# Component sums by accumulating transfers, one scalar product moved to GpSimd, h vectors loaded once: a graph layer on one core

## What was changed

Chunk 17, the "ss" product of group 3, leaves VectorE; GpSimd makes it as a thirteenth product, and there are four `G` buffers instead of three. For groups 2 and 3 component 1 is added onto component 0 by a transfer within the on-chip memory that accumulates, issued by GpSimd, instead of a GpSimd add. The h vectors are loaded from memory once instead of twice, and ScalarE makes three copies of them (32 partitions each) instead of one (64 partitions). The sources of groups 1 to 3 are made inside the accumulation of the mixed chunk ahead of them. The places of GpSimd products, sums and copies in the order change with it.

```diff
-SS_SIZES = (2, 2, 2, 2)
+SS_SIZES = (2, 2, 2, 0)
...
-    NB = 3
+    NB = 4
...
-    H_LOADS = 16 * (1 + 2)
+    H_LOADS = 16 * (1 + 1)
...
-    COPIES = 5
+    COPIES = 7
...
-    order_g = ["g", "g", "v", "g", "g", "g", "x", "v", "g", "g", "g", "v", "g", "g", "g", "v", "g"]
-    G_AFTER = [1, 2, 5, 6, 7, 9, 10, 12, 13, 14, 16, 18]
-    V_AFTER = [3, 8, 13, 19]
+    order_g = ["g", "g", "v", "g", "g", "g", "x", "v", "g", "g", "d2", "g", "g", "g", "g", "d3", "g", "g"]
+    DMA_ADDS = [2, 3]
+    G_AFTER = [1, 2, 5, 6, 7, 10, 11, 12, 13, 14, 15, 16, 18]
+    V_AFTER = [3, 8, 15, 18]
     TWO_PARTS = [2, 3]
-    W_AFTER = {2: 11, 3: 18}
-    RIDERS = ["v0", "v1", "v2", "w3"]
+    W_AFTER = {2: 13, 3: 17}
+    RIDERS = ["v0", "v1", "w2", "w3"]
...
-    DOUBLE = {13: [0], 14: [1, 2], 18: [3], 19: [4]}
+    DOUBLE = {11: [0], 12: [1], 13: [2], 14: [3, 4], 17: [5], 18: [6]}
...
-            for b in range(2):
-                sp.dma_start(v_ba[u][V * b:V * b + V, 1:1 + JV, :, :].rearrange("p j c n -> p (j c n)"),
-                             hv_rows[t]).then_inc(h_in[u], 16)
+            sp.dma_start(v_ba[u][0:V, 1:1 + JV, :, :].rearrange("p j c n -> p (j c n)"), hv_rows[t])\
+                .then_inc(h_in[u], 16)
...
+        def add_by_dma(t, k):
+            pool.wait_ge(made, t * NCH + vv_first[k] + 1)
+            pool.sem_inc(passed_pool, 1)
+            pool.dma_start(VP[k % 2][:, 0, :, :], VP[k % 2][:, 1, :, :], accum_op=ALU.add).then_inc(dma_added[k], 16)
...
-                to, frm = v_ba[u][S:128, 1:1 + JV, :, :], v_ba[u][0:S, 1:1 + JV, :, :]
+            if i < 3:
+                to, frm = v_ba[u][V * i + V:V * i + 2 * V, 1:1 + JV, :, :], v_ba[u][0:V, 1:1 + JV, :, :]
...
                 for side in range(2):
                     for c in range(C3):
                         ins = add(2 + c, sum_w[:, k, :], p[:, C3 * side + c, :], side == 0, side == 1)
+                        if next_sources and side == 1 and c == C3 - 1:
+                            ins.then_inc(taken, 1)
+                    if next_sources and side == 1 and not early:
+                        next_sources()
                     if (at_chunk[at], side) in rides:
                         ride(t, u, (at_chunk[at], side))
+                    if next_sources and side == 0 and early:
+                        next_sources()
...
             for n in range(NCH):
-                if n in vv_first[1:]:
-                    sources(t, u, vv_first.index(n), last)
...
+                    if n in odd_at[:-1]:
+                        i = odd_at.index(n) + 1
+                        accumulate(t, at, u, p, lambda: sources(t, u, i, last), not SS_SIZES[i])
```

More of the change, by code:

```diff
@@ L710, in nodes @@
     half_added = sem("half_added")
+    dma_added = [sem(f"dma_added{k}") for k in range(KV)]
     added_v = sem("added_v")
@@ L806, in nodes @@
         assert [m for _, m in done] == list(range(NG if what == "g" else KV))
+    only_dma = DMA_ADDS
+    v_made = {k: i for i, k in enumerate(k for k in range(KV) if k not in only_dma)}
     def last_g(n):
@@ L916, in products @@
             k, j0 = chunks_g[g]
-            pool.wait_ge(s_more_in[k - 1], t * 32 + 32)
+            if k == 0:
+                pool.wait_ge(s_in[u], (t - u) * 16 + 32)
+                by = s_b[u][:, :]
+            else:
+                pool.wait_ge(s_more_in[k - 1], t * 32 + 32)
+                by = s_more[:, k - 1, :]
             if g == 0:
@@ L923, in products @@
                 G[g % NB][:, :, :], s_a[u][:, j0:j0 + JG, :],
-                s_more[:, k - 1, :].unsqueeze(1).broadcast_to((128, JG, T)), ALU.mult).then_inc(made_g, 1)
+                by.unsqueeze(1).broadcast_to((128, JG, T)), ALU.mult).then_inc(made_g, 1)
         def add_components(t, k):
@@ L928, in add_components @@
             pool.wait_ge(made, t * NCH + vv_at[k] + 1)
[L929 to L932, removed]
             nc.gpsimd.tensor_tensor(vp[:, 0, :, :], vp[:, 0, :, :], vp[:, 1, :, :], ALU.add)\
                 .then_inc(half_added, 1)
-            whole = [q for q in range(KV) if q not in TWO_PARTS]
+            whole = [q for q in range(KV) if q not in DMA_ADDS]
             pool.wait_ge(half_added, t * len(whole) + whole.index(k) + 1)
@@ L950, in body @@
                 elif what == "v":
-                    add_components(t, n)
+                    add_components(t, [k for k in range(KV) if k not in only_dma][n])
+                elif what[0] == "d":
+                    add_by_dma(t, int(what[1:]))
                 elif not is0(t):
@@ L974, in double @@
                 act.wait_ge(h_in[u], (t - u) * (H_LOADS // 2) + H_LOADS)
-                to, frm = v_ba[u][S:128, 1:1 + JV, :, :], v_ba[u][0:S, 1:1 + JV, :, :]
+            if i < 3:
+                to, frm = v_ba[u][V * i + V:V * i + 2 * V, 1:1 + JV, :, :], v_ba[u][0:V, 1:1 + JV, :, :]
                 to, frm = (a.rearrange("p j c n -> p (j c n)") for a in (to, frm))
             else:
-                to, frm = s_a[u][S:128, 2 * i - 2:2 * i, :], s_a[u][0:S, 2 * i - 2:2 * i, :]
+                to, frm = s_a[u][S:128, 2 * i - 6:2 * i - 4, :], s_a[u][0:S, 2 * i - 6:2 * i - 4, :]
             nc.scalar.activation(to, frm, ACT.Copy).then_inc(h_ready, 1)
@@ L1126, in _, with accumulate @@
         starts = {g: min(n for n, st in enumerate(plan) if g in groups(st[0])) for g in range(2 + C3)}
-        def accumulate(t, at, u, p):
+        def accumulate(t, at, u, p, next_sources=None, early=False):
             kind, k, c = plan[at]
@@ L1156, in accumulate, with wait_vector_sum @@
                         ins = add(2 + c, sum_w[:, k, :], p[:, C3 * side + c, :], side == 0, side == 1)
+                        if next_sources and side == 1 and c == C3 - 1:
+                            ins.then_inc(taken, 1)
+                    if next_sources and side == 1 and not early:
+                        next_sources()
                     if (at_chunk[at], side) in rides:
                         ride(t, u, (at_chunk[at], side))
-            return ins
+                    if next_sources and side == 0 and early:
+                        next_sources()
+            return ins
+        def wait_vector_sum(t, m):
+            if m in only_dma:
+                pe.wait_ge(dma_added[m], t * 16 + 16)
+            else:
+                pe.wait_ge(added_v, t * len(v_made) + v_made[m] + 1)
         first_ride = min(rides)
@@ L1171, in ride @@
             if piece == 0 and what == "v":
-                pe.wait_ge(added_v, t * KV + m + 1)
+                wait_vector_sum(t, m)
             if piece == 0 and what == "w":
@@ L1216, in body @@
                     pe.wait_ge(made, t * NCH + n + 1)
-                    ins = accumulate(t, at, u, P[p_before[n] % NP])
-                    ins.then_inc(taken, 1)
+                    p = P[p_before[n] % NP]
+                    if n in odd_at[:-1]:
+                        i = odd_at.index(n) + 1
+                        accumulate(t, at, u, p, lambda: sources(t, u, i, last), not SS_SIZES[i])
+                    else:
+                        accumulate(t, at, u, p).then_inc(taken, 1)
                     at += 1
```

## The computation

```
h  = relu(layernorm(x))
# edges: msg from h[dst], edge_attr;  agg = segment_sum(msg, src)
a0, a1 = agg[:, :64], agg[:, 64:].reshape(n, 32, 3)
xs, xv = h[:, :64],   h[:, 64:].reshape(n, 32, 3)
u0 = einsum('nu,nv,uvw->nw', xs, a0, Wu_ss) / 64 + einsum('nui,nvi,uvw->nw', xv, a1, Wu_vv) * c
u1 = (einsum('nu,nvi,uvw->nwi', xs, a1, Wu_sv) + einsum('nui,nv,uvw->nwi', xv, a0, Wu_vs)) * d
u0 += xs @ Lu_s / 8 ;  u1 += einsum('nui,uw->nwi', xv, Lu_v) * e
out = x + h + concat(u0, u1)
```

## Where the time went without the edit

| what | value |
|---|---|
| time, median of 3 | 6038.29 us |
| the profiled execution, its time / its span | 6036.96 us / 6035.0 us |
| busy in the span: TensorE, VectorE, ScalarE, GpSimd | 5622.8, 5546.0, 2639.6, 5547.1 us |
| busy in 1000 us of the node stage (3000 to 4000 us): TensorE, VectorE, ScalarE, GpSimd | 967.1, 995.7, 403.2, 977.2 us |
| the DMA engines in that stretch | 78% busy, 166 GB/s |
| granted TensorE clock in that stretch | 1.00 |
| first sources of one tile to those of the next | 3003.04 to 3046.26 us: 43.2 us |
| one GpSimd product / one add of two components | 2346 / 2341 to 2464 ns |
| issue of `out<-Y` on GpSimd; issue to landing | 0.8 us; 4.4 us (312.5 KB) |

### Profiler output for the unedited kernel

How to read it: one execution, slowest core, us unless ns; L and a number is a source line. 1 busy time by engine, 2 the same in 40 slices (tenths; PEclk the granted TensorE clock), 3 DMA queues, 4 the chain that set the end, 5 groups by cost and what they waited for, 6 DMA issues and landing times.

```text
span 6035.0 us, 125184 instructions
## 1 busy us (share of the span) xinstructions
PE 5622.8 (93%) x41800; PEld 2892.2 (48%) x41800; DVE 5546.0 (92%) x8328; ACT 2639.6 (44%) x4401; POOL 5547.1 (92%) x2729
## 2 busy tenths in 40 slices
PE   4999999999779999999999999999999999999998
PEld 4998898888723333333333333333333333333333
DVE  4877787878679999999999999999999999999998
ACT  3655555555433434343434344444434343434343
POOL 4888888888779999999999999999999999999998
PEclk7999999999989999999999999999999999999999
DMA  8666666666578787878787878787778777777775
GB/s 284 138 122 121 123 125 119 124 124 121 95 165 174 158 173 158 173 158 173 159 172 161 171 161 171 160 171 161 170 161 170 163 170 163 168 165 167 165 166 108
DMA packets 512855, 943.14 MB, mean 156 GB/s; under 512 B 234704, under 2 KB 397888, under 8 KB 494972
## 3 DMA queue, kind: packets, MB, share of 16 engines
q1 hardware_dynamic: 296300, 811.97, 59.5%
q0 software_dynamic: 216400, 129.70, 13.9%
HBM read 745.55 MB, written 226.52 MB: 161 GB/s over the span
## 4 chain that ended last, share of the span: by engine, by line
PE 32%; DVE 26%; issue 12%; ACT 1%; DMA 0%; DVEq 0%; POOL 0%; SPq 0%; ACTq 0%; POOLq 0%
DVE VP L1076 15%; PE U L1150 13%; DVE P L1076 11%; PE ring L1107 6%; PE U L1133 6%; PE U L1182 3%; PE U L1139 2%; ACT ring L998 1%; PE ring L1091 1%; PE ring L1093 1%; DMA v_more<-sum_vectors 0%; DVEq L1054 0%; DVEq L1067 0%; DMA A<-agg 0%; POOL G L922 0%
## 5 line engine op out<-in xcount | busy, mean ns | idle before, releaser
L922 POOL TENSOR_TENSOR G<-s_a,s_more 128x1000 f32<-128x1000 f32 x1200 | 2775.5, 2346 | 31.1 <-DMA s_more<-sum_scalars 31.1
L1076 DVE TENSOR_TENSOR P<-ring,v_ba 128x3000 f32<-128x3000 f32 x800 | 2586.6, 3276 | 18.3 <-PE ring L1107 17.3
L1133 PE MATMUL U<-P,sum_w 128*32 128x500 f32 x9600 | 1454.7, 584 | 122.6 <-DVE P L1076 122.6
L1182 PE MATMUL U<-VP,w_vv 128*32 128x500 f32 x3200 | 1445.9, 584 | 0.3 <-POOL VP L937 0.3
L1076 DVE TENSOR_TENSOR VP<-ring,v_ba 128x2000 f32<-128x2000 f32 (+1 forms) x800 | 1335.8, 1712 | 54.9 <-ACT ring L998 54.9
L1150 PE MATMUL U<-G,w_ss 128*32 128x500 f32 x9600 | 1249.8, 588 | 6.2
L998 ACT ACTIVATE ring<-v_more 128x1000 f32<-128x1000 f32 x600 | 477.8, 796 | 1306.7 <-DVE P L1076 1253.0
L359 POOL DMA_INDIRECT agg<-total,to_i x400 | 812.1, 2030 | 187.8 <-issue 129.3
L1133 PEld LDWEIGHTS U<-P,sum_w 128*32 128x32 f32 x9600 | 364.9, 109 | 927.1 <-issue 489.7
L1107 PE MATMUL ring<-s_a,w_u 64*128 64x500 f32 x1600 | 778.0, 606 | 33.5 <-DVE VP L1076 20.6
L643 PE MATMUL acc<-msg,same 125*125 125x164 f32 x3200 | 782.2, 398 | 1.0 <-ACT total L565 0.9
(11 more groups left out here) (80 smaller groups left out, 7432.3 us busy)
## 6 DMA issues: line engine op xcount, KB each, us to landing
v_more<-sum_vectors SPq DMA_DIRECT2D x400, 562.5 KB, 11.5
s_a<-h_scalars SPq DMA_DIRECT2D x100, 1000.0 KB, 10.9
v_ba<-h_vectors SPq DMA_DIRECT2D x200, 375.0 KB, 6.1
v_ba<-sum_vectors SPq DMA_DIRECT2D x400, 187.5 KB, 5.3
s_more<-sum_scalars SPq DMA_DIRECT2D x600, 125.0 KB, 6.9
sum_vectors<-st SPq DMA_DIRECT2D x600, 62.5 KB, 1.7
agg<-zeros POOLq DMA_DIRECT2D x25, 1262.5 KB, 36.7
xn<-x SPq DMA_DIRECT2D x100, 312.5 KB
```

The lines of the kernel that those rows point to most:

```text
L922: nc.gpsimd.tensor_tensor(G[g % NB][:, :, :], s_a[u][:, j0:j0 + JG, :], s_more[:, k - 1, :].unsqueeze(1).broadcast_to((128, JG, T)), ALU.m ...
L1076: nc.vector.tensor_tensor(out, banks(n).unsqueeze(2).broadcast_to((128, end - first, repeats, T)), b, ALU.mult).then_inc(made, 1)
L1133: return nc.tensor.matmul(to, w, moving, start=(at == starts[g] and begin), stop=(at == stops[g] and end))
L1182: ins = nc.tensor.matmul(to, w[:, V * half:V * half + V], moving, start=(n == first_ride and not half), stop=(n == last_ride))
```

## Measured

The edit cost 9.6% of the run time.

| | before | after |
|---|---|---|
| time, median of 4 | 6037.8 us | 6671.74 us (6578.13 to 6690.6) |
| profiled execution, its time / its span | 6036.96 / 6035.0 us | 6687.54 / 6685.9 us |
| ratio to before | | 1.0959, 95% interval 1.0918 to 1.1 |
| busy of 1000 us in the node stage: TensorE, VectorE, ScalarE, GpSimd | 967.1, 995.7, 403.2, 977.2 | 917.3, 865.1, 450.2, 852.4 |
| DMA engines in that stretch | 78% | 75% |

A forecast was written before the change was run, and what follows sets the result against it. VectorE was taken to set the pace, GpSimd nearly as full: 43.2 - 1.1 + 0.5 + 0.45 + 0.4 = 43.45 us a tile, 43.55 with the transfers. A hundred tiles add about 30 us, the start 5: 6070 us, between 5985 and 6135.

The forecast's parts named there:

- some more for the two 500 KB accumulating transfers, since the DMA engines are already 78% busy: Node stage, each tile: the two transfers on already busy DMA engines lift a tile from 43.45 to 43.55 us.
- 0.5 us of idle time at chunk 12 and 0.45 us at chunk 15, for fills that stand behind the copies: ScalarE's three copies delay the fills of chunks 12 and 15, so VectorE idles 0.5 and 0.45 us a tile.
- GpSimd, put at about 42.3 us a tile, would not bind: GpSimd gains one product and two transfer issues, loses two adds: about 42.3 us a tile, under the 43.55 forecast.
- VectorE sheds 1.1 us a tile, and 0.4 us come back at the sources: VectorE loses one scalar product, about 1.1 us; TensorE's extra accumulation costs it 0.3 us, late last-group sources 0.1 us.

## Review

### Why the prediction was wrong

**Main cause of the measured outcome.** The loss of 634 us comes from the accumulating transfers, about 390 us, of which the second lands too late, and from the three copies on ScalarE, about 300 us. With the product buffers apart (a tile's last GpSimd product and the next tile's first no longer share one) and one copy, the kernel takes 6389 us with the transfers and 6001 us without: 388 us. With three copies it is 6707 against 6302 us: 405 us. The copies cost 6302 - 6001 = 301 us without the transfers and 6707 - 6389 = 318 us with them. 388 + 301 us on top of the 6001 us, which is 37 us under the kernel before, gives 6690 us; the changed kernel took 6672 us (6578 to 6690).

Both prices hold a part that is not the wait itself but the lower clock that TensorE was granted behind some waits. In the profiled execution of the changed kernel 56 of 98 tiles take 51 to 52 us and the others 46.5 to 50. In one of the long tiles the accumulation and the sources behind the transfer took 5.5 us at a clock of 0.50, in one of the short ones 2.9 us at 1.00, with landings of 12.8 and 12.9 us. In the kernel with one copy and the buffers apart, where the transfers cost 388 us, TensorE's matmuls stand 223.5 us waiting for them. The rest goes with the lower clock behind such waits and with fills that wait for later loads; no run separates the two.

**Direction.** Slower was forecast, with 6070 us and at most 6135 us. The direction held; the size was wrong by a factor of twenty: 634 us, not 32. Three sums of the forecast are slightly off, and none matters here: its terms give GpSimd 42.45 us a tile, not 42.3, VectorE alone 42.1, not 42.15, and a hundred tiles at 43.55 us add 35 us, not 30.

**The step that failed: "some more for the two 500 KB accumulating transfers, since the DMA engines are already 78% busy", put at 0.1 us a tile.** They cost 3.9 us a tile. The 78% is a mean over the tile. Where the second transfer is issued, right behind VectorE's chunk 15, the DMA engines were already full in the kernel before, because the 2250 KB of `v_more` for the next tile (sums that ScalarE's fills read) and other loads start there. Busy time by stretch of the kernel before (us; busy of TensorE, its weight loads, VectorE, ScalarE, GpSimd; clock; DMA share; GB/s), the second stretch from the end of its chunk 15 on:

```profile
3020.10:3024.60 4.50, 4.44 (x44) 1.19 (x40) 4.50 (x2) 2.31 (x3) 4.50 (x3) 1.00 1.03 223
3024.60:3036.00 11.40, 10.18 (x84) 2.98 (x76) 11.40 (x7) 2.11 (x3) 11.22 (x5) 1.00 1.04 220
```

The same view of the changed kernel, while the second transfer is under way:

```profile
3140.00:3153.00 13.00, 11.64 (x92) 3.11 (x92) 11.36 (x6) 2.11 (x3) 6.81 (x4) 0.88 1.04 232
```

A share of 1.04 means no room in either. In the last tile, which loads nothing for a next one, both transfers landed in under 5 us; in the other tiles looked at the second took 12.5 to 13.5 us. The answers for their line, the last tile first, then around the second of one tile:

```profile
L948 POOL DMA_DIRECT2D VP<-VP x2: 862/1019/1176, 6651.7 to 6661.5; - x2
DMA to landing us min/median/max: 4.5/4.6/4.7
```

```profile
L948 POOL DMA_DIRECT2D VP<-VP x1: 881/881/881, 3140.0 to 3140.0; - x1
DMA to landing us min/median/max: 12.9/12.9/12.9
```

The experiment agrees: with `v_more` loaded in the first tile only and the buffers apart, the transfers made cost nothing (6301.5 us, against 6302 us with `v_more` loaded and no transfers, and VectorE's waits are the same). It is the share that counts and not this one load: with `v_more` left out and the buffers shared, a tile's first transfer, for which nothing waits, still took 10.2 to 10.8 us beside other loads, at a share of 0.94 to 0.95, and its second 5.7 to 6.4 us. The Trainium skill, "DMA: Bandwidth & Descriptors", section "Queues, rings and completion order", says that each DMA engine goes round its queues packet by packet; by that rule a small transfer behind a large load on another queue is served in turn with it, and landings of 13 us beside the load and 5 us without agree. How the turns fall was not measured here.

The prediction also asked only how full the DMA engines are, not by when the transfer must land. From chunk 15 to TensorE's need for the sum lie chunks 16 to 18, 1.1 + 3.2 + 3.2 us of VectorE, then about 2.5 us of TensorE, 10 us in all. A landing in 5 us is free. One in 13 us stops TensorE, which works through a fixed order, so the next tile's sources come late and VectorE with them. The wait of the matmuls was 2.91 us in one tile and 1.36 us in another, 2.3 us a tile in the mean (227.8 us in all).

**0.5 us of idle time at chunk 12 and 0.45 us at chunk 15, for fills that stand behind the copies: the right mechanism, mis-sized.** Without transfers and with separate buffers chunk 12 still waited 34.7 us of 1000 (22 times, 1.6 us each) and chunk 15 18.7 us (22 times, 0.85 us each). That is 2.4 us a tile, and all copies together cost 3.0, three times the 0.95 forecast. The sum kept the fill of chunk 11 at its old place. But ahead of it ScalarE copies the turned sums, when TensorE has turned them. Before, it began 0.9 us ahead of chunk 10 (3010.58 against 3011.50 us); after, 0.4 us behind its start. The timeline of ScalarE in the changed kernel, whose chunk 10 starts at 3123.62 us:

```profile
3123.99 0.59 ACT L979 ACTIVATE st<-ring 128x500 f32<-128x500 f32 x1 [2.44 <-PE ring L1106]
```

So the row of copies, behind which the fills of chunks 12 and 15 wait, starts 1.3 us later. The remaining 0.6 us of the 3.0 are waits for sources (1.2 us a tile with three copies, 0.6 us with one), and they come with the clock. Because chunks 15 and 16 are late, TensorE waits 2.04 us for VectorE before the sources of group 3. In four of nine tiles looked at, the clock behind that wait was 0.62 to 0.72, and chunk 3 of the next tile waited 1.8 to 2.05 us; in the other five the clock was 1.00 and chunk 3 waited 0.41 us, as it does with one copy. One tile of each kind, in the kernel without transfers and with the buffers apart:

```profile
3106.66:3109.86 3.20, 3.20 (x24) 1.14 (x28) 3.07 (x2) 1.01 (x1) 0.83 (x1) 1.00 1.07 226
3151.85:3155.05 3.20, 3.20 (x12) 1.04 (x16) 2.84 (x2) 1.01 (x1) 0.85 (x1) 0.62 1.07 216
```

A copy of 32 partitions takes 2704 ns and one of 64 took 2705 ns, so three copies of 32 partitions take as long as three of 64. The Trainium skill, "ScalarE: Activation LUTs", section "Step-by-step: what each stage is for", has one element per cycle and lane; these two durations agree.

**GpSimd, put at about 42.3 us a tile, would not bind: right by work, wrong by order.** 13 products over four buffers, taken in turn and started anew each tile, tie the first product of a tile to the last of the one before. That closes a second loop: product buffer, two products and the sum for group 0 on GpSimd, TensorE's use of it beside chunk 3, and the rest of the tile. It costs 193 us where there is one copy and no transfer (6194 against 6001 us), but in the changed kernel nothing, as the transfer's loop is longer: with separate buffers alone the kernel took 6707 us. For the same reason leaving out the transfers alone brought only 187 us (6485 us).

**VectorE sheds 1.1 us a tile, and 0.4 us come back at the sources: about right.** Without transfers, with one copy and separate buffers, 6001 us: 0.37 us a tile less than before. By these terms it would have been 0.7. That kernel also leaves out the transfers' additions, so it shows no gain that can be had. The sources inside the accumulations and the fourth buffer were not tried by themselves.

### What to carry to other kernels

Before work is moved onto the DMA engines, take their share in the very stretch where it will run, and the time from its issue to the moment that its result is needed; a mean over the loop says nothing of either. A transfer that lands in 5 us with room on the DMA engines and in 13 us beside a 2250 KB load has to be issued away from that load, or be needed later. When a tile gets longer and no engine is full, look for loops across tiles, and undo suspects in pairs: two loops of nearly equal length hide each other, and each edit alone then looks worthless. A wait put on TensorE can cost more than its own length, as the work behind it may run at the lower clock. When the number of products of a tile changes, check which buffers its last and the next tile's first one get.

### What the runs showed of the hardware

- In the changed kernel a 500 KB accumulating transfer within the on-chip memory took 4.5 to 5.8 us to land where the DMA engines were 57 to 87% busy in its stretch, 9.9 to 13.5 us beside loads (92% and more in the stretches looked at), and mostly 0.88 us of GpSimd to issue.
- TensorE's granted clock fell in the changed kernel after some of its waits. It had waited 1.93 us for VectorE before 3139.47 us; the clock was then 0.55, near the lower of its two levels (1.2 GHz), and the sources of group 3 took 3.4 us instead of 1.9. It does not fall after each such wait: in the kernel without transfers and with the buffers apart it was 1.00 after 2.05 us of waiting in one tile and 0.62 after 2.04 us in another. What decides was not found. By stretch of the changed kernel, ahead of the wait, behind it and later:

```profile
3128.00:3139.00 11.00, 9.54 (x74) 3.21 (x74) 9.40 (x4) 10.93 (x10) 11.00 (x6) 1.00 0.86 193
3139.40:3143.00 3.60, 3.53 (x12) 1.16 (x16) 2.83 (x3) 1.06 (x2) 3.45 (x4) 0.55 1.06 234
3144.00:3154.00 10.00, 8.64 (x86) 2.17 (x74) 8.13 (x5) 1.10 (x2) 3.81 (x3) 1.00 1.02 230
```

So to the 1.93 us that TensorE waited came another 1.5 us for the sources behind it, and VectorE's chunk 17 waited 0.78 us for them.
